# A fused decoder layer: cross attention rebuilt as (P ctx) Wv with row and column groups, weights centred by products, and every expert on the normalised input

## The chip, the cores and the metric

The kernel runs on the 8 cores of one Trainium2 chip. Each core computes half of one of four sequences, 128 of its 256 rows, alone: there is no traffic between cores. The metric is the time of the slowest core in microseconds (us).

## What is computed

Everything is float32. For x (4, 256, 128) and a context ctx (4, 1601, 64), three pre-norm sublayers are added to x:

```
x = x + selfattn(layernorm(x))          # 8 heads of 16, causal; scores + head_scales * (q.dir)(k.dir); @ w_out
q = layernorm(x) @ Wq + bq;  k = ctx @ Wk + bk;  v = ctx @ Wv + bv
x = x + softmax(q k^T) @ v              # one head of 128, 1601 keys, no mask, no output product
h = layernorm(x)
w = top 2 of 8 of sigmoid(h @ gate_w + bias), normalised to sum 1
out = 0.1 * (shared(h) + sum_e w_e * expert_e(h))   # each: gelu(h @ up + b) @ down + b, 128 -> 512 -> 128
x = x + out / (max |out| + 1e-6)
```

All nine experts (eight and the shared one) are computed for all rows.

## The kernel before

The code is written per engine: PE (TensorE), ACT (ScalarE), DVE (VectorE), POOL (GpSimd) and SP (which issues DMAs) each run their own list in program order, and named semaphores (`wait_ge`, `then_inc`) connect the lists. So an instruction that waits holds back all behind it on its engine. A core has eight PSUM banks of 512 columns, four called `scores` and four called `upper`.

**Head** (L361 to L431). PE issues 38 bf16 products of zeros (`busy(WARM_START)`), then the masks. DVE takes mean and variance of x, PE turns the means, DVE subtracts them from the transposed x (`xcT`). The power -1/2 for every layernorm (`rstd_of`, L317) is on POOL. PE turns rstd, ACT copies it to `rstdT`, DVE scales q (two halves, by `head_mask`) and k (two halves). Head scores are products of 32 rows, four heads in four row groups. After each batch DVE takes the maximum of two heads, ACT the exponential of each head, PE turns the probabilities, DVE and ACT copy them to SBUF (`probsT`), and `sum_heads` multiplies by the values in 32-column groups.

**Weights**. During this stage DVE centres w_out and Wv (subtracts each row's mean and keeps it as a column 0, so V = 129 columns) and works out b2 = Wk bq by a product and a sum (L780 to L793). PE computes w2 = Wq Wk^T (L491).

**Residuals.** x1 = x0 + oT^T wout (DVE, L801, from `x1_bank`); the centred transposed part `x2cT` comes by a second product. ACT takes the sum of squares (`sum_squares`, L612), POOL the power, PE turns it, and DVE makes `qx` in two passes: times rstd, plus b2 (L808, L809).

**Cross attention** (L477 to L556, L811 to L853). The values vx = ctx Wv of all 13 key tiles are computed by PE in its waits (`context_values`, scheduled by `WAITING`) and copied out by ACT. Scores run over the 1601 keys in four runs (`RUNS`). The first two runs (`EARLY = 2`) take the exponential with their own maximum, the other two with the maximum over all; `rescale` and the sum of exponentials correct for that at the end, in three DVE passes that add three partial sums to x (`x2`). For each run: ACT exponential, PE turns of each tile (`turn_run`), a copy to `cprobsT`, PE products with vx (`sum_run`).

**Experts** (L563 to L603). x2 is turned to `x3cT`. `up(0)` uses it unscaled, before rstd is there; DVE then scales the result (`pre`, L863). From x3T (normalised) on, PE runs gate, up(1), and then up(e+2), down(e) in turn. A stage is four products of 128x128. ACT takes the gelu of each tile, DVE adds each expert's result with its weight `mix`, the last product adds the sum to the shared expert's.

## Time and profile before

| what | value |
|---|---|
| time, median of 3 runs | 51.78 us (51.73 to 51.88) |
| profiled execution | 51.89 us, span 50.1 us |
| spans of the eight cores | 49.1 to 50.1 us |
| busy share: PE, DVE, ACT, POOL | 89%, 56%, 52%, 12% |
| data moved by one core | 6.86 MB |

The span runs from the first to the last instruction of the slowest core, core 1; the rest of the profiled time lies around it. PE's share includes products of zeros that only keep it running. Times of instructions below are on core 1, counted from the start of its span.

### The profile page before, as it was taken

How to read it: one execution, taken by the hardware profiler on the slowest of the kernel's cores; microseconds unless marked ns; L12 is line 12 of the kernel's file. 1: busy time of each engine (PE TensorE's matmuls, PEld its weight loads, DVE VectorE, ACT ScalarE, POOL GpSimd, SP SyncE). 2: the span in 40 equal slices, each digit the busy share in tenths (PEclk: the TensorE clock that was granted, in tenths of full speed). 3: DMA queues.
4: the chain of work that ended last, by engine and by line, in shares of the span. 5: the costliest groups of instructions: out<-in, count | busy, mean ns of one | idle time of the engine just before them, and what ended most of it. 6: DMA issues, size and time to landing. Idle time of an engine off the chain costs nothing.

```text
span 50.1 us, 1069 instructions; the slowest of 8 cores (49.1 to 50.1 us)
## 1 busy us (share of the span) xinstructions
PE 44.8 (89%) x386; PEld 38.9 (78%) x386; DVE 28.1 (56%) x95; ACT 26.1 (52%) x86; POOL 5.8 (12%) x19
## 2 busy tenths in 40 slices
PE   2999999999999999999999929999999999999500
PEld 2999497478677799944999719999999999999300
DVE  0921837399759940428987452607898535318330
ACT  0901132479925229546978732399955954772000
POOL 4700280000000004000000031290000000000000
PEclk9999999999999999999999999999999999999999
DMA  0279989999899989997721000000000000000001
GB/s 0 10 247 265 271 240 257 277 314 334 294 304 366 392 314 334 334 303 211 199 110 31 0 0 0 0 7 0 0 0 0 0 0 0 0 13 0 0 0 52
DMA packets 1669, 6.86 MB, mean 137 GB/s; under 512 B 320, under 2 KB 960, under 8 KB 1280
## 3 DMA queue, kind: packets, MB, share of 16 engines
q1 hardware_dynamic: 1520, 6.60, 44.3%
q10 hardware_dynamic: 144, 0.20, 1.1%
q8 instruction: 3, 0.05, 0.4%
q14 instruction: 2, 0.02, 0.1%
HBM read 6.73 MB, written 0.07 MB: 136 GB/s over the span
## 4 chain that ended last, share of the span: by engine, by line
PE 80%; DVE 12%; issue 2%; ACT 1%; DVEq 0%
PE scores L572 17%; PE upper L587 16%; PE upper L359 9%; PE scores L516 5%; DVE nmax L757 5%; PE scores L448 5%; PE scores L481 4%; PE scores L538 4%; PE upper L526 3%; PE upper L538 2%; PE scores L436 2%; PE scores L366 2%; PE upper L481 2%; PE scores L406 1%; DVE probsT L763 1%
## 5 line engine op out<-in xcount | busy, mean ns | idle before, releaser
L706 ACT ACTIVATE hid<-scores,ffn_in 128x128 f32<-128x128 f32 x32 | 8.9, 374 | 3.1 <-PE scores L572 3.1
L587 PE MATMUL upper<-expert_in,hid 128*128 128x128 f32 x72 | 9.2, 275 | 0.0
L587 PEld LDWEIGHTS upper<-expert_in,hid 128*128 128x128 f32 x72 | 8.6, 192 | 0.0
L572 PE MATMUL scores<-x3T,expert_in 128*128 128x128 f32 x64 | 8.4, 276 | 0.0
L572 PEld LDWEIGHTS scores<-x3T,expert_in 128*128 128x128 f32 x64 | 7.7, 192 | 0.0
L359 PE MATMUL upper<-zeros 128*128 128x128 bf16 x40 | 4.5, 309 | 1.0 <-DVE zeros L720 1.0
L899 DVE SCALAR_TENSOR_TENSOR acc<-upper,mix,acc 128x128 f32<-128x128 f32 x8 | 2.8, 351 | 4.0 <-PE upper L587 3.9
L359 PEld LDWEIGHTS upper<-zeros 128*128 128x128 bf16 x40 | 4.2, 146 | 1.0 <-DVE zeros L720 1.0
L320 POOL TENSOR_TENSOR rstd<-var_eps,minus_half 128x1 f32<-128x1 f32 (+1 forms) x3 | 1.8, 606 | 24.9 <-ACT squares L615 21.5
L813 DVE TENSOR_REDUCE run_nmax<-scores 128x1 f32<-128x512 f32 (+2 forms) x4 | 2.2, 572 | 1.5 <-PE scores L516 1.5
L516 PE MATMUL scores<-cT,qx 128*128 128x512 f32 (+2 forms) x8 | 2.9, 499 | 0.0
L481 PE MATMUL scores<-wv,cT 65*128 65x129 f32 x18 | 2.7, 275 | 0.0
L436 PE MATMUL scores<-ident,probs 128*128 128x128 f32 x16 | 2.6, 281 | 0.0
L895 DVE SCALAR_TENSOR_TENSOR acc<-down_b_in,mix,acc 128x128 f32<-128x128 f32 x7 | 2.5, 352 | 0.2
L763 DVE COPY probsT<-scores 128x512 f32<-128x512 f32 x3 | 2.1, 688 | 0.9 <-PE scores L436 0.9
L448 PE MATMUL scores<-probsT,v 128*32 128x128 f32 x32 | 2.5, 279 | 0.1
L516 PEld LDWEIGHTS scores<-cT,qx 128*128 128x128 f32 x8 | 1.4, 190 | 1.2 <-issue 1.0
L481 PEld LDWEIGHTS scores<-wv,cT 65*128 65x128 f32 x18 | 2.4, 194 | 0.0
L636 ACT ACTIVATE probs<-scores,nmax 128x256 f32<-128x256 f32 x4 | 1.8, 472 | 0.9 <-DVE nmax L757 0.9
L538 PE MATMUL scores<-vx,cprobsT 128*128 128x129 f32 x16 | 2.1, 274 | 0.0
L448 PEld LDWEIGHTS scores<-probsT,v 128*32 128x32 f32 x32 | 1.5, 109 | 0.7 <-issue 0.3
L526 PE MATMUL upper<-ident,cprobs 128*128 128x128 f32 (+1 forms) x13 | 2.0, 279 | 0.0
(159 smaller groups left out, 75.2 us busy)
## 6 DMA issues: line engine op xcount, KB each, us to landing
expert_in<-expert_w SPq DMA_DIRECT2D x3, 1536.0 KB, 15.7
down_b_in<-down_b SPq DMA_DIRECT2D x1, 576.0 KB, 21.7
cT<-ctxT SPq DMA_DIRECT2D x1, 400.2 KB, 7.0
cross_in<-cross_pack SPq DMA_DIRECT2D x1, 384.0 KB, 5.3
key_in<-key_pack ACTq DMA_DIRECT2D x1, 192.5 KB, 4.3
qv_in<-qv_pack SPq DMA_DIRECT2D x1, 129.0 KB, 3.8
x_in<-x_pack SPq DMA_DIRECT2D x1, 128.5 KB, 4.1
xT_in<-xT SPq DMA_DIRECT2D x1, 128.0 KB, 4.1
```

What stands on the lines that cost most here:

```text
L359: mm(prod[:, 0:P], zeros[:], zeros[:], start=True, stop=True)
L436: last = tr(bank[:, at + t * P:at + (t + 1) * P], probs[:, ORDER[n], t * P:(t + 1) * P], ident[:])
L448: last = mm(heads_bank[rows, :], head_values(t, h), probsT[:, h, t * P:(t + 1) * P], start=(h % 2 == 0 and t == 0), stop=(h % 2 == 1 and t ...
L481: last = mm(vx_bank[group][0:m, at:at + V], cT[0:KD + 1, j * P:j * P + m], wv[:], start=True, stop=True)
L516: mm(run_scores(i), qx[:], cT[:, lo:hi], start=True, stop=True).then_inc(cscore_filled, 1)
L526: last = tr(bank[0:m, n * P:(n + 1) * P], cprobs[:, j * P:j * P + m], ident[:])
L538: product = mm(bank, cprobsT[0:m, j, :], vx[0:m, j, :], start=(j == first), stop=(j == last))
L572: last = mm(scores[:, at:at + P], up_in(e, i), x3T[:] if e else x3cT[:], start=True, stop=True)
L587: last = mm(bank, hid[:, e % 4, i, :], down_in(e, i), start=(i == 0), stop=(e < E and i == IT - 1))
L706: a.activation(hid[:, e % 4, i, :], scores[:, at:at + P] if e else pre[:, i, :], ACT.Gelu, bias=ff("up_b")[:, e * IT + i:e * IT + i + 1]). ...
L763: d.tensor_copy(probsT[:, a:b + 1:b - a, :], turned_bank[n][:].rearrange("p (a k) -> p a k", a=2)).then_inc(probsT_ready[n], 1)
L899: last = d.scalar_tensor_tensor(out=acc[:], in0=down_bank[e % 3][:, 0:C], scalar=mix[:, e:e + 1], in1=acc[:], op0=ALU.mult, op1=ALU.add)
```

## The change

- **Centring.** A matrix `centre` (identity minus 1/128, with a column of 1/128 ahead) is built on POOL. x, w_out, Wv and Wq Wk^T are centred or extended by products with it, and DVE's statistics of weights go. x itself, with the residual, is added in PSUM by products (`own_x`), and the sum of squares reads PSUM.
- **Head.** q and k are copied unscaled by ACT (`q_raw`, `k_raw`) ahead of rstd; DVE then scales straight from PSUM's rstd: half of q, all of k, the other half of q. The other half of x comes by a DMA of its own on ACT's queue.
- **Cross attention.** ctxT is stored on two halves of the partitions (7 tiles below, 6 above) and ctx a second time as rows (`ctx_in`, 416 KB). b2's part of the scores is written first by products with b2 (`bias_tiles`), then qx's is added (`score_tiles`), each on 64 rows, low and high half in turn. One early step holds tiles 0 to 2 and 7 to 9, with one maximum and one exponential of 768 columns; the rest take the maximum over all. Turned probabilities multiply ctx rows into 64-column groups (`sum_keys`, alternately), and only the result is multiplied by Wv. `rescale` is a power on POOL of the difference of true maxima, for which PE computes two columns `c` (qx and bq against bk) that ACT copies. The values vx, their copies and the DVE passes on x2 go.
- **Experts.** All nine take x3T; `pre` goes; the first four ups stand ahead of the first down.
- **Queues.** down_b's DMA moves ahead of the last group of experts, ctx's stands behind ctxT's. The early probabilities are copied by DVE, the last two groups by ACT behind rescaleT.

The diff, cut to its core (blocks in the order PE's head, PE, ACT, DVE; `bank(n, lo, hi)` is a stretch of PSUM bank n, `turned_column` a transpose of a broadcast column):

```diff
-RUNS = [(0, 4), (4, 8), (8, 11), (11, KT)]
-EARLY = 2
-SECOND = range(2, 4)
-KEYS = [(a * P, min(b * P, NK)) for a, b in RUNS]
+LOW = 7
+EARLY_TILES = ((0, 3), (7, 10))
+REST_TILES = ((3, 7), (10, KT))
+EARLY = EARLY_TILES[0][1]
+ORDER_KEYS = [j for some in (*EARLY_TILES, *REST_TILES[::-1]) for j in range(*some)]
+REST_HIGH = 2 * EARLY
+REST_LOW = REST_HIGH + KT - REST_TILES[1][0]
...
-WARM_START = 38
+WARM_START = 30
+WARM_RSTD = 4
 WARM_SCORES = 10
-WARM_TURNS = [5, 6, 4]
+WARM_TURNS = 3
+WARM_CROSS = 6
+WARM_LAST = 14
...
+        TURNS = [(0, EARLY, 0), (EARLY, REST_HIGH, 1), (REST_HIGH, REST_LOW, 3), (REST_LOW, REST_LOW + 2, 0),
+                 (REST_LOW + 2, KT, 1)]
...
+            g.memset(root_eps[:], math.sqrt(C * EPS))
+            g.memset(centre[:, 0:1], 1.0 / C)
+            link(g.memset(centre[:, 1:V], -1.0 / C))
+            diagonal(centre[:, 1:V], ALU.not_equal, 1.0 - 1.0 / C).then_inc(centre_ready, 1)
...
+            pe.wait_ge(centre_ready, 1)
+            pe.wait_ge(xT_loaded, 16)
+            mm(bank(4, 0, T), centre[:, 1:V], xT_in[:], start=True, stop=True).then_inc(xc_filled, 1)
...
+            pe.wait_ge(wkg_ready, 1)
+            mm(bank(7, 0, T), wkg[:], xcT[:], start=True, stop=True).then_inc(k_filled, 1)
+            busy(bank(5, 0, P), WARM_RSTD)
...
+            def own_x(to):
+                mm(to[:, 0:V], xT_in[:, 0:P], centre[:], start=True, stop=False)
+                mm(to[:, V:], ident[:], root_eps[:], start=False, stop=False)
...
+            pe.wait_ge(probs_ready, 3)
+            pe.wait_ge(cross_loaded, 16)
+            mm(wout_bank, cf("woutT"), centre[:], start=True, stop=True)
+            mm(w2_bank, cf("wqT"), cf("wkT_twice_bk"), start=True, stop=True)
+            turn_two(1)
+            mm(b2_bank, cf("wkT_twice_bk")[:, 0:P], cf("bq"), start=True, stop=True).then_inc(weights_filled, 1)
+            own_x(x1_bank)
+            turn_two(2)
+            turn_head(6, last_bank[0]).then_inc(probs_turned, 1)
...
+            mm(wv_bank, cf("wvT_twice"), centre[:], start=True, stop=True).then_inc(wv_filled, 1)
+            pe.wait_ge(b2_ready, 1)
             pe.wait_ge(wout_ready, 1)
             pe.wait_ge(oT_ready, 1)
-            mm(x1_bank, oT[:], wout[:], start=True, stop=True).then_inc(x1_filled, 1)
-            mm(turn[0][:, 0:P], wout[:, 1:V], oT[:], start=True, stop=True).then_inc(norm_turned, 1)
-            context_values(WAITING["centred"])
+            mm(x1_bank[:, 0:V], oT[:], wout[:], start=False, stop=True).then_inc(x1_filled, 1)
+            mm(x2c_bank, wout[:, 1:V], oT[:], start=True, stop=True).then_inc(x2c_filled, 1)
...
+            def bias_tiles(some, high, to):
+                half = slice(high * KD, (high + 1) * KD)
+                mm(tile_scores(some, to), b2[half, :].to_broadcast([KD, P]), tile_keys(some, high),
+                   start=True, stop=False)
+            def score_tiles(some, high, to):
+                half = slice(high * KD, (high + 1) * KD)
+                return mm(tile_scores(some, to), qx[half, :], tile_keys(some, high), start=False, stop=True)
...
+            pe.wait_ge(cT_loaded, 16)
+            for high in range(2):
+                bias_tiles(EARLY_TILES[high], high, early_bank[high])
...
+            mm(qx_bank, w2[:, 0:P], x2cT[:], start=True, stop=True).then_inc(qx_filled, 1)
             pe.wait_ge(rstd_ready, 2)
-            tr(prod[:, 0:P], rstd[:, 1, 0:1].to_broadcast([P, P]), ident[:]).then_inc(rstd_turned, 1)
-            context_values(WAITING["query"])
+            turned_column(qx_rstd_bank, rstd[:, 1, 0:1]).then_inc(rstd_turned, 1)
+            for high in range(2):
+                bias_tiles(REST_TILES[high], high, rest_bank[high])
             pe.wait_ge(qx_ready, 1)
-            for i, (lo, hi) in enumerate(KEYS):
-                if i < 2:
-                    pe.wait_ge(vx_ready, i + 2)
-                mm(run_scores(i), qx[:], cT[:, lo:hi], start=True, stop=True).then_inc(cscore_filled, 1)
+            for high in range(2):
+                last = score_tiles(EARLY_TILES[high], high, early_bank[high])
+            last.then_inc(cscore_filled, 1)
+            for high in range(2):
+                score_tiles(REST_TILES[high], high, rest_bank[high]).then_inc(cscore_filled, 1)
+            mm(c_bank[:, 0:1], x2cT[:], w2[:, P:V], start=True, stop=True)
+            mm(c_bank[:, 1:2], cf("bq").to_broadcast([P, P]), cf("wkT_twice_bk")[:, C:], start=True, stop=True
+               ).then_inc(c_filled, 1)
+            pe.wait_ge(wv_ready, 1)
+            own_x(x2_bank)
+            mm(x2_bank[:, 0:V], oT[:], wout[:], start=False, stop=False)
+            mm(x2_bank[:, 0:V], cf("bv").to_broadcast([P, P]), centre[:], start=False, stop=False)
...
+            def sum_keys(to, places, start, stop):
+                for i in places:
+                    group, m = (i - places[0]) % 2, tile_rows(ORDER_KEYS[i])
+                    last = mm(to[group * KD:(group + 1) * KD, :], ctx_in[0:m, ORDER_KEYS[i], :], cprobsT[0:m, i, :],
+                              start=start and i < places[0] + 2, stop=stop and i >= places[-1] - 1)
+                return last
+            pe.wait_ge(c_ready, 1)
+            busy(bank(0, 0, P), WARM_CROSS)
+            turn_keys(0, 1)
+            turn_keys(1, 1)
+            turn_keys(2, 2)
+            pe.wait_ge(ctx_loaded, 16)
+            pe.wait_ge(cprobsT_ready[0], 1)
+            sum_keys(early_sum_bank, range(0, EARLY), True, False)
+            pe.wait_ge(cprobsT_ready[1], 1)
+            turn_keys(3, 3)
+            turn_keys(4, 3)
+            sum_keys(early_sum_bank, range(EARLY, REST_HIGH), False, True).then_inc(early_filled, 1)
+            pe.wait_ge(rescale_ready, 1)
+            turned_column(rescale_bank, rescale[:]).then_inc(rescale_turned, 1)
+            pe.wait_ge(cprobsT_ready[2], 1)
+            sum_keys(context_bank, range(REST_HIGH, REST_LOW), True, False)
+            pe.wait_ge(crden_ready, 1)
+            pe.wait_ge(rescaleT_ready, 1)
+            turned_column(crden_bank, crden[:]).then_inc(crden_turned, 1)
+            pe.wait_ge(cprobsT_ready[3], 1)
+            sum_keys(context_bank, range(REST_LOW, REST_LOW + 2), False, False)
+            pe.wait_ge(cprobsT_ready[4], 1)
+            sum_keys(context_bank, range(REST_LOW + 2, KT), False, False)
+            pe.wait_ge(early_sum_ready, 1)
+            mm(context_bank, ident[:], early_sum[:], start=False, stop=True).then_inc(context_filled, 1)
+            pe.wait_ge(context_ready, 1)
+            mm(x3_bank, wv[:, 1:V], context[:], start=True, stop=False)
+            mm(x3_bank, centre[:, 1:V], cf("bv").to_broadcast([P, P]), start=False, stop=True).then_inc(x3_filled, 1)
+            mm(x2_bank[:, 0:V], context[:], wv[:], start=False, stop=True).then_inc(x2_filled, 1)
...
+            busy(bank(0, 0, P), WARM_LAST)
+            pe.wait_ge(rstd_ready, 3)
+            turned_column(x3_rstd_bank, rstd[:, 2, 0:1]).then_inc(rstd_turned, 1)
+            busy(bank(0, 0, P), WARM_TURNS)
+            pe.wait_ge(x3T_ready, 1)
             up(0)
             pe.wait_ge(ffn_loaded, 16)
-            pe.wait_ge(x3T_ready, 1)
             mm(gate_bank, x3T[:], ff("gate_w"), start=True, stop=True).then_inc(gate_filled, 1)
             up(1)
+            up(2)
+            up(3)
...
+            copy(w2[:], w2_bank, math.sqrt(C)).then_inc(w2_ready, 1)
+            copy(b2[:], b2_bank).then_inc(b2_ready, 1)
...
+            act.wait_ge(x1_filled, 1)
+            sum_squares(1, x1_bank)
...
+            copy(qx_raw[:], qx_bank).then_inc(raw_ready, 1)
+            act.wait_ge(wv_filled, 1)
+            copy(wv[:], wv_bank).then_inc(wv_ready, 1)
+            act.wait_ge(c_filled, 1)
+            copy(c_parts[:], c_bank).then_inc(c_ready, 1)
+            act.wait_ge(early_max_ready, 1)
+            a.activation(cprobs[:, 0:2 * EARLY * P].rearrange("p (b k) -> p b k", b=2),
+                         two_banks(early_bank[0], EARLY * P), ACT.Exp, bias=step_nmax[:, 0:1],
+                         accum_out=cden[:, 0:1]).then_inc(cprobs_ready, 1)
+            act.wait_ge(cmax_ready, 1)
+            for n, (high, place) in enumerate(((1, REST_HIGH), (0, REST_LOW))):
+                scores = tile_scores(REST_TILES[high], rest_bank[high])
+                a.activation(cprobs[:, place * P:place * P + scores.shape[1]], scores, ACT.Exp, bias=cnmax[:, 0:1],
+                             accum_out=cden[:, n + 1:n + 2]).then_inc(cprobs_ready, 1)
+            act.wait_ge(rescale_turned, 1)
+            copy(rescaleT[:], rescale_bank).then_inc(rescaleT_ready, 1)
+            for n in (3, 4):
+                lo, hi, at = TURNS[n]
+                act.wait_ge(cprobs_turned, n + 1)
+                copy(cprobsT[:, lo:hi, :].rearrange("p j k -> p (j k)"), bank(at, 0, (hi - lo) * P)
+                     ).then_inc(cprobsT_ready[n], 1)
+            act.wait_ge(crden_turned, 1)
+            copy(crdenT[:], crden_bank).then_inc(crdenT_ready, 1)
...
-                if e == 0:
-                    act.wait_ge(pre_ready, 1)
-                else:
-                    act.wait_ge(up_filled, e + 1)
+                act.wait_ge(up_filled, e + 1)
...
+            def scale_q(j):
+                d.scalar_tensor_tensor(out=q[:, j, :], in0=q_raw[:], scalar=qf("head_mask")[:, j:j + 1],
+                                       in1=bank(5, 0, P), op0=ALU.mult, op1=ALU.mult).then_inc(q_ready, 1)
+            dve.wait_ge(qv_loaded, 16)
+            dve.wait_ge(q_raw_ready, 1)
+            dve.wait_ge(rstd_turned, 1)
+            scale_q(0)
+            dve.wait_ge(k_raw_ready, 1)
+            d.tensor_tensor(k[:], k_raw[:], bank(5, 0, T), ALU.mult).then_inc(k_ready, 1)
+            scale_q(1)
...
-            d.bn_stats(bn[0:KD + 1, 1, :], wv_bv)
...
-            for dst, src, mean, ready in ((wv, wv_bv, wv_mean[:, 0:1], wv_ready),
-                                          (wout, cf("wout"), wout_mean[:, 0:1], wout_ready),
-                                          (x0, xf("x_own"), mean_var[:, 0, 0:1], x0_ready)):
-                d.tensor_copy(dst[:, 0:1], mean)
-                d.tensor_scalar(dst[:, 1:V], src, mean, None, ALU.subtract).then_inc(ready, 1)
-            link(d.tensor_tensor(bq_wk[:], cf("wk_bk"), cf("bq"), ALU.mult))
-            d.tensor_reduce(b2[:], bq_wk[:], X, ALU.add)
...
-            d.tensor_tensor(x1[:, 0:V], x1_bank, x0[:], ALU.add).then_inc(x1_ready, 1)
...
+            dve.wait_ge(cscore_filled, 1)
+            d.tensor_reduce(step_nmax[:, 0:1], two_banks(early_bank[0], EARLY * P), XY, ALU.max, negate=True
+                            ).then_inc(early_max_ready, 1)
+            for high in range(2):
+                dve.wait_ge(cscore_filled, 2 + high)
+                last = d.tensor_reduce(step_nmax[:, 1 + high:2 + high], tile_scores(REST_TILES[high], rest_bank[high]),
+                                       X, ALU.max, negate=True)
             link(last)
+            d.tensor_reduce(cnmax[:], step_nmax[:], X, ALU.min).then_inc(cmax_ready, 1)
...
+            link(d.scalar_tensor_tensor(out=den_sum[:], in0=cden[:, 0:1], scalar=rescale[:, 0:1], in1=cden[:, 1:2],
+                                        op0=ALU.mult, op1=ALU.add))
+            link(d.tensor_tensor(den_sum[:], den_sum[:], cden[:, 2:3], ALU.add))
+            d.reciprocal(crden[:], den_sum[:]).then_inc(crden_ready, 1)
+            dve.wait_ge(rescaleT_ready, 1)
+            dve.wait_ge(early_filled, 1)
+            d.tensor_tensor(early_sum[:], early_sum_bank, rescaleT[:], ALU.mult).then_inc(early_sum_ready, 1)
+            dve.wait_ge(crdenT_ready, 1)
+            dve.wait_ge(context_filled, 1)
+            d.tensor_tensor(context[:], context_bank, crdenT[:], ALU.mult).then_inc(context_ready, 1)
+            dve.wait_ge(x3_filled, 1)
+            d.tensor_tensor(x3cT[:], x3_bank, x2cT[:], ALU.add).then_inc(x3cT_ready, 1)
...
-            d.tensor_tensor(pre[:], scores[:, 0:BANK].rearrange("p (i t) -> p i t", i=IT),
-                            rstdT[:, 0:P].unsqueeze(1).to_broadcast([P, IT, P]), ALU.mult
-                            ).then_inc(pre_ready, 1)
```

## Rows read from the trace of the kernel before

**Rows 1.** Page: busy time (share of the span), busy tenths in 40 slices, DMA issues
```profile
PE 44.8 (89%) x386; PEld 38.9 (78%) x386; DVE 28.1 (56%) x95; ACT 26.1 (52%) x86; POOL 5.8 (12%) x19
...
PE   2999999999999999999999929999999999999500
...
DMA  0279989999899989997721000000000000000001
...
xT_in<-xT SPq DMA_DIRECT2D x1, 128.0 KB, 4.1
```

**Rows 2.** Mean granted TensorE clock of the slowest core
```profile
core 1: 50.1 us, clock 1.000
```

**Rows 3.** Timeline of the head: start us, us, engine line operation
```profile
0.99 4.23 PE L359 MATMUL upper<-zeros 128*128 128x128 bf16 x38 [0.99 <-DVE zeros L720]
...
1.17 0.42 SPq L289 DMA_DIRECT2D xT_in<-xT  x1
...
7.40 0.38 ACT L610 ACTIVATE rstdT<-upper 128x256 f32<-128x256 f32 x1
...
7.82 0.61 DVE L748 SCALAR_TENSOR_TENSOR q<-upper,qv_in,rstdT 128x128 f32<-128x128 f32 x2 [0.84 <-ACT rstdT L610]
...
8.34 0.48 DVE L753 TENSOR_TENSOR k<-upper,rstdT 128x128 f32<-128x128 f32 x2
...
8.87 0.71 PE L406 MATMUL scores<-k,q 32*128 32x256 f32 x8
```

**Rows 4.** Timeline, head sums to the product with w_out
```profile
13.50 0.51 ACT L636 ACTIVATE probs<-upper,nmax 128x256 f32<-128x256 f32 x1
...
16.52 0.28 ACT L610 ACTIVATE rdenT<-upper 128x128 f32<-128x128 f32 x1 [0.56 <-PE upper L470]
...
17.43 0.28 DVE L796 TENSOR_TENSOR oT<-scores,rdenT 128x128 f32<-128x128 f32 x1
...
17.86 0.46 PE L497 MATMUL scores<-wout,oT 128*128 128x129 f32 x2
```

**Rows 5.** Timeline, second layernorm
```profile
18.36 0.29 DVE L801 TENSOR_TENSOR x<-scores,x 128x129 f32<-128x129 f32 x1 [0.64 <-PE scores L497]
...
18.69 0.31 ACT L615 ACTIVATE squares<-x 128x129 f32<-128x129 f32 x1 [0.90 <-DVE x L801]
...
19.24 0.55 POOL L320 TENSOR_TENSOR rstd<-var_eps,minus_half 128x1 f32<-128x1 f32 x1 [11.63 <-ACT squares L615]
...
20.27 0.29 DVE L808 TENSOR_TENSOR qx<-qx_raw,upper 128x128 f32<-128x128 f32 x1 [1.40 <-PE upper L508]
...
20.60 0.29 DVE L809 TENSOR_SCALAR qx<-qx,b 128x128 f32<-128x128 f32 x1
```

**Rows 6.** Timeline, first part of cross attention
```profile
21.12 2.85 PE L516 MATMUL scores<-cT,qx 128*128 128x512 f32 x8
...
22.18 0.69 DVE L813 TENSOR_REDUCE run_nmax<-scores 128x1 f32<-128x512 f32 x1 [1.29 <-PE scores L516]
...
22.90 0.69 ACT L677 ACTIVATE cprobs<-scores,run_nmax 128x512 f32<-128x512 f32 x1 [1.04 <-DVE run_nmax L813]
...
23.83 0.63 PE L526 MATMUL upper<-ident,cprobs 128*128 128x128 f32 x4
```

**Rows 7.** Timeline, third layernorm and the last product
```profile
29.20 0.31 ACT L615 ACTIVATE squares<-x 128x129 f32<-128x129 f32 x1 [0.68 <-DVE x L852]
...
30.02 0.46 PE L572 MATMUL scores<-x3cT,expert_in 128*128 128x128 f32 x2 [0.47 <-DVE x3cT L856]
...
30.72 0.29 DVE L859 SCALAR_TENSOR_TENSOR x3T<-x3cT,upper 128x128 f32<-128x128 f32 x1 [0.85 <-PE upper L577]
...
46.64 0.39 PE L592 MATMUL upper<-acc,ident 128*128 128x128 f32 x2
```

**Rows 8.** Chain that ended last: start us, us, engine line
```profile
14.33 0.56 PE scores L448 x8
...
33.40 0.89 PE upper L587 x8
```

More of the change, by code:

```diff
@@ L186, in decoder_half @@
         mix = sb("mix", [P, E])
-        pre = sb("pre", [P, IT, P])
         hid = sb("hid", [P, 4, IT, P])
@@ L657, in _ @@
-            keep_values(0)
-            act.wait_ge(qx_filled, 1)
-            a.activation(qx_raw[:], turn[1][:, 0:P], ACT.Copy, scale=math.sqrt(C)).then_inc(raw_ready, 1)
-            keep_values(1)
-            for n in range(2, LATE):
-                keep_values(n)
-            def keep_run(i):
-                lo, hi = RUNS[i] if i else (0, SECOND[0])
-                act.wait_ge(cprobs_turned, i + 1)
-                copy(cprobsT[:, lo:hi, :].rearrange("p j k -> p (j k)"), run_bank[i][:, 0:(hi - lo) * P]
-                     ).then_inc(cprobsT_ready[i], 1)
```

534 lines of the change are left out of this document (195 added, 339 removed).

## The prediction

> **What bounds the kernel now.** I read the page first. Its busy shares show TensorE (PE) busy for 89% of the span of 50.1 us [rows 1, 2], but a share is a mean over stages, so the next view is the chain of work that ended last and then the timeline, stage by stage. The timeline divides at five points for which every engine waits: first head scores at 8.87 [rows 3], the product with w_out at 17.86 [rows 4], first key scores at 21.12 [rows 6], the squares of the second residual at 29.20 and the normalised x3T, whose 0.29 us begin at 30.72, at 31.01 [rows 7]. From there to the end PE is the bound: in the chain each stage of four f32 products takes 0.89 us, 0.223 a product, without a gap [rows 8], and the last product stands at 46.64 [rows 7]. Before x3T the stages are chains through DVE, ACT and POOL, with PE filling the waits. The reader should see that a product removed counts only where PE is what the next engine waits for, and that each extra pass from PE to DVE and back costs its latencies in full.
>
> The profiled execution took 51.89 us: its span of 50.1 and 1.8 around it, which I keep. It is 0.11 above the median of the three runs; I add the sum to the median.
>
> **Head, to the first scores.** Centring by statistics and a DVE subtraction becomes one product of 256 columns (two of 128: 0.45 us) that waits for xT, issued at 1.17 [rows 3] and landed 4.1 us later, at 5.3 [rows 1]; some 60 KB less stand ahead of it. At the start 38 fills take 4.23 us, 0.111 for 128 columns of bf16 [rows 3]: that is the 1.2 GHz level, though the mean granted clock reads 1.000 [rows 2]. 30 fills end at 4.3, so PE idles about a microsecond before xT comes. The new chain is xc product, ACT copy (0.38 for 256 columns), wkg product and copy, k product, four fills, rstd's transposes, then on DVE half of q (0.31) and k (0.42, an estimate from two halves in 0.48). Today DVE does both halves of q (0.61) and k behind ACT's copy of rstd [rows 3]: 0.7 us of that chain goes, but rstd's transposes move behind the k product. With the products at the upper level this gives first scores at 8.6; with the first of them at the lower level (xc 0.9, masks doubled) 9.15. I take the middle, 8.87: **0.0, from -0.3 to +0.3**. The extra memsets on POOL end before rstd's input exists, so they are hidden; without that cover they cost under 0.6.
>
> **Head sums to the product with w_out.** The eight exponentials bound the first part (the last starts at 13.50 [rows 4]) and stay. Behind the turns PE then has eight, six and two head products; today's batch of four (8 instructions) holds the chain for 0.56, 0.14 a product [rows 8]. From the turn of head seven at about 14.35: 1.1, a turn 0.3, 0.85, the turn of rden 0.15, 0.3, ending at 17.0 to 17.2. Today oT begins only at 17.43 [rows 4], for DVE is held by the means and centring of w_out, Wv and x and by b2; those twelve DVE instructions go. But PE now waits for b2 ahead of that product, and ACT reaches b2 only after w_out, rden and w2: 0.28 for rden [rows 4], as much for w2, 0.2 for b2, behind rden's turn at 16.8: 17.55. So the product starts at 17.55, not 17.86: **-0.3, from -0.6 to 0.0**. rden's broadcast goes from DVE to POOL, where no row has it; between nothing and the 0.55 of POOL's pow [rows 5] I take 0.4, and it has about 1 us of room before its turn.
>
> **To the key scores.** With x's own part added by PE, the DVE addition (0.29 and 0.05 of wait) leaves the path, and with the bias in the scores so does the second DVE pass on qx (0.33 from start to start) [rows 5]. From the product's start S: squares S+0.45, POOL's power S+1.0 to S+1.55, turn S+1.6, qx S+2.05 to S+2.35. But in PE's queue the bias products of the late keys (512 and 321 columns) stand before the wait for qx: S+1.75 and 0.86 us with both row groups side by side, to S+2.65. At full width all 1601 columns take 2.85 us with their last result [rows 6]. The nearest row for row groups is the head scores: four of 256 columns in 0.71 with the last result, where one after another they would need 1.78 [rows 3]; so I take side by side. First scores at S+2.65 against today's S+3.26: **-0.6, from -0.8 to +0.2** (the last if the groups run in turn, when early bias 1.3 and late bias 1.4 both delay).
>
> **Cross attention.** Today 8.08 us from the first key scores (U) to the squares [rows 6, 7]. After, from U:
> - Early scores, 2x384 columns side by side, reach DVE at U+0.9. Their maximum, 0.69 for 512 columns [rows 6], is an estimated 0.97 for 768: U+1.9.
> - ACT may not start the exponential then. In its queue stands the wait for c_filled, and PE issues c only behind all late scores (U+1.6): product U+2.0, ACT's copy U+2.4. This wait of 0.5 is not in the words of the change. The exponential of 768, from 0.69 at 512 [rows 6] and 0.38 at 256 [rows 3], is an estimated 0.95; its sum reaches PE 0.24 after its end, as today (22.90 and 0.69, to 23.83). Turns start at U+3.6, today at U+2.7 [rows 6].
> - PE then: nine turns at 0.14 (four in 0.63 with the last result [rows 6]) to U+4.9; three context products of 64 columns at 0.14 to 5.3; four turns 5.95; three products 6.4; rescale's turn 6.6; three products 7.05. ACT copies rescaleT after that turn (6.85 to 7.15) and only behind it, in the same queue, the last two groups of turned probabilities, long since in PSUM: 0.38 each, to 7.9. Their products end at 8.25, the identity product at 8.5.
> - The tail is new: DVE's context U+8.7 to 9.0, then the wv, bv and x2 products in PE's order, 3 x 0.22 and 0.2 to their reader: squares at U+9.8. Today one DVE pass follows the last sum.
>
> That is 9.8 against 8.08: **+1.7**. Removed are 13 value products (2.9 us at 0.223), 1.2 us of scores, 1.1 of sums; but the value products lie almost all in PE's waits ahead of the scores, so they are worth little on the path. The lower end is -0.8 (PE alone bounds it, below), the upper +2.4 (groups in turn). POOL's chain to rescale (two tensor_scalar, a subtraction, a pow) begins at U+3.3; at nothing to 0.55 each it ends between U+3.9 and U+5.6, ahead of its use at 6.4; later than that, it delays ACT's copies one for one.
>
> A batch on two 32-column groups takes 0.56, where four products ideally side by side would take 0.45 [rows 8]; the sum uses the row. The Trainium skill (TensorEngine Tiling (Array Packing), Key Properties) says that changing the tiling mode drains the engine; the trace agrees, if the 0.11 is that drain, and by this rule the new code, which alternates turns and sums, pays it at every change. By the same page's Theoretical Speedup, up to twice for 64 columns, an estimate for the batches would be 0.4 us less in all.
>
> **Experts.** Today up(0) runs on x3cT before rstd is there, from 30.02 [rows 7], and `pre` scales it; the unbroken run after x3T holds 8 up and 9 down stages. After, all nine ups follow x3T: one more stage of 0.89 [rows 8]. **+0.9**, at least 0.85, for nothing else can fill that slot, and squares, power, turn and x3T (29.20 to 31.01 [rows 7]) stay as long. ACT and the mix have room: the gate comes one stage later, three stages before its first use. The fills (14 and 3) end before rstd and x3T do.
>
> DMA: cross_pack loses 126 KB, ctxT gains 48 and the new ctx has 416: 340 KB more ahead of the experts, 1.1 us at 300 GB/s. Today the DMA engines are quiet from 27.5 us [rows 1], the first expert is wanted at 30.02 and the last group much later. At nothing; if that cover is gone, 1.1 at most.
>
> **Sum.** 0.0 - 0.3 - 0.6 + 1.7 + 0.9 = +1.7 us; 51.78 + 1.7 = **53.5 us**.
>
> **Rivals.**
> 1. PE bounds the cross attention (faster). For it: PE is at 9 tenths in every slice from 21 to 28.7 us [rows 1]. Then what PE loses counts: scores -1.2, sums -1.1, the late value product -0.2; the tail adds 1.2 and the identity and two turns 0.5. 8.08 becomes 7.3, and the whole is 0.0 - 0.3 - 0.6 - 0.8 + 0.9 = -0.8: 51.0. It decides from a cross stage of 8.1 downward. Against it: ACT's waits for c and rescaleT, which PE cannot shorten. Doubling by groups, as the page says, belongs to this case. 0.13.
> 2. Half way: groups gain more than the rows show and half of ACT's waits fall under other work. Cross +0.9: 52.7. 0.22.
> 3. The idle microsecond before xT keeps PE at the 1.2 GHz level through k, and the row groups run in turn: head +0.3, key scores +0.6 more: 54.4. For it: the fills at 0.111. Against: the head scores' 0.71. 0.12.
> 4. It goes as summed: 53.5, own range 53.0 to 54.0. 0.47.
> 5. Small terms cancel and nothing changes: 51.8. 0.06.
>
> **Numbers.** A measurement can tell 0.3%, 0.16 us, from no change. Faster is case 1, 0.13; same is case 5, 0.06; slower is the rest, 0.81. The range takes cases 2 and 4 and nearly all of 3: 51.9 to 54.4, with 0.15 below it and 0.05 above.
>
> **What would show it.** First scores near 8.9, the w_out product near 17.55, key scores 20.2, the first turn of keys 23.8 with ACT held until its copy of c, ACT's last two copies of cprobsT only after rescaleT, squares near 30.0, x3T near 31.8 with nine up stages behind it, span 51.8. I am wrong if the cross stage takes 8.1 or less, or if x3T stands before 31.0.

## The result: 3.8 us slower, twice the predicted loss

| | kernel before | kernel after |
|---|---|---|
| median (range), 4 runs each | 51.80 us (51.73 to 51.88) | 55.59 us (55.31 to 55.79) |
| ratio after to before | | 1.073 [1.068, 1.078] |
| profiled execution; its span | 51.89; 50.1 | 55.31; 53.5 |

The direction was right and the size was not: +3.8 where +1.7 stood, outside the range of 51.9 to 54.4. (Ratios and intervals leave out an execution in which one die ran over 1% longer at a lower granted clock, or that took over 1.5% more than the kernel's fastest; that leaves two of the four of before_fills30 and one of the four of before_all_norm, too few for an interval, and three of the five of after_xT_first.) What to look at first are the cores of the profiled execution, span and mean granted TensorE clock:

```profile
core 0: 51.8 us, clock 1.000
core 1: 52.1 us, clock 1.000
core 2: 53.5 us, clock 0.996
```

The metric is the slowest core, and here one core is more than a microsecond behind the rest; in each of the four runs one to three cores were at 53.4 to 54.0 and the others at 50.8 to 52.5. The page of the slowest core:

```profile
PE 46.3 (86%) x399; PEld 38.8 (72%) x399; DVE 22.2 (41%) x70; ACT 24.7 (46%) x85; POOL 8.3 (15%) x29
...
PE   2992799699999999999999696899999999999600
```

DVE lost 5.9 us of work and POOL gained 2.5 [rows 1]. PE has a new gap in the fourth digit (4.0 to 5.4 us) and others in the 23rd and 25th (29.4 to 30.8 and 32.1 to 33.4, around the tail of the cross stage).

Once the first head scores stand, all cores of the kernel before, and all of the kernel after, agree in the length of every stage to 0.02 us. So the stages can be compared between any cores, and what differs from core to core is the head alone. The table gives, in us, how long each stage took on the slowest core of either kernel, from one milestone to the next; the left column of before is [rows 3 to 7].

| stage | before | after | measured | predicted |
|---|---|---|---|---|
| to first head scores | 8.87 | 10.58 | +1.71 | 0.0 |
| to the product with w_out | 8.99 | 8.29 | -0.70 | -0.3 |
| to first key scores | 3.26 | 2.64 | -0.62 | -0.6 |
| to squares of the second residual | 8.08 | 10.25 | +2.17 | +1.7 |
| to x3T | 1.52 | 1.55 | +0.03 | 0.0 |
| to the last product | 15.92 | 16.75 | +0.83 | +0.9 |
| sum | 46.64 | 50.06 | +3.42 | +1.7 |

The sum is 3.42, as between the two profiled executions; the medians are 3.79 apart, because the profiled execution of after was its fastest (55.31) and that of before its slowest (51.89). All behind the head comes to +1.71, the predicted total, but by luck: the stage to w_out gained 0.4 more than predicted and cross attention lost 0.5 more. The head was to cost nothing and cost as much again. The timeline of the head of core 2 (start, duration, engine, line), TensorE and the two DVE steps:

```profile
0.98 3.38 PE L380 MATMUL banks<-zeros 128*128 128x128 bf16 x30 [0.98 <-DVE zeros L727]
...
5.68 1.19 PE L396 MATMUL banks<-xT_in,centre 128*128 128x256 f32 x2 [1.32 <-DMA xT_in<-xT]
...
6.67 0.64 PE L392 MATMUL banks<-masks,identb 128*128 128x256 bf16 x2
...
7.95 0.64 PE L407 MATMUL banks<-xcT,qv_in 128*128 128x128 f32 x2
8.38 0.80 PE L409 MATMUL banks<-xcT,wkg 128*128 128x256 f32 x2
9.01 0.39 PE L380 MATMUL banks<-zeros 128*128 128x128 bf16 x4
...
9.76 0.35 DVE L745 SCALAR_TENSOR_TENSOR q<-q_raw,qv_in,banks 128x128 f32<-128x128 f32 x1 [3.66 <-PE banks L385]
10.02 0.41 DVE L753 TENSOR_TENSOR k<-k_raw,banks 128x256 f32<-128x256 f32 x1
...
10.58 0.71 PE L423 MATMUL banks<-k,q 32*128 32x256 f32 x8 [0.52 <-DVE k L753]
```

The same products on core 0, which did not fall behind:

```profile
0.98 3.28 PE L380 MATMUL banks<-zeros 128*128 128x128 bf16 x30 [0.98 <-DVE zeros L727]
5.21 0.67 PE L396 MATMUL banks<-xT_in,centre 128*128 128x256 f32 x2 [0.95 <-DMA xT_in<-xT]
5.72 0.38 PE L392 MATMUL banks<-masks,identb 128*128 128x256 bf16 x2
...
6.45 0.46 PE L407 MATMUL banks<-xcT,qv_in 128*128 128x128 f32 x2
6.74 0.65 PE L409 MATMUL banks<-xcT,wkg 128*128 128x256 f32 x2
```

On core 2 thirty fills take 3.38 us, all at the 1.2 GHz level; PE then idles 1.32 us, and everything up to the k product stays at that level (xc 1.19, two mask products 0.64); the k product, 0.80 where core 0 has 0.65, is the last that it touches. On core 0 the last fills are already faster (3.28 in all), and after an idle of 0.95 the same products take 0.67 and 0.38. From the start of the xc product to the scores it is 4.90 us on core 2 and 3.59 (5.21 to 8.80) on core 0. The level is read here from the durations, for the granted clock on record is 1.00 in this stretch of core 2 too; on core 4 of the experiment after_xT_first, where the record shows 0.50, the same four fills take 0.63 and the product with Wq and the k product 0.80 and 1.06.

A gap alone does not decide it. Core 1 ran its thirty fills in the same 3.38 us, idled 1.18, and had the upper level:

```profile
5.54 0.67 PE L396 MATMUL banks<-xT_in,centre 128*128 128x256 f32 x2 [1.18 <-DMA xT_in<-xT]
```

On cores 3, 5 and 6 xT landed early, PE did not idle (0.08 at most), and the lower level ended within the second pair of mask products, with scores at 8.64 to 9.16.

The chain that ended last, through the cross stage of core 2 (start, duration):

```profile
21.97 1.50 PE banks L509 x7
...
25.01 0.34 PE banks L380 x6
25.35 1.01 PE banks L542 x9
26.45 0.62 PE banks L549 x6
27.07 0.59 PE banks L542 x4
27.66 0.58 PE banks L549 x6
28.24 0.25 PE banks L385
28.49 0.58 PE banks L549 x6
29.07 0.25 PE banks L385
29.33 0.59 PE banks L549 x8
29.91 0.43 PE banks L578 x2
30.44 0.30 DVE context L810
30.79 0.49 PE banks L581 x2
...
31.76 0.38 ACT squares L635 x2
```

The chain stays on PE from the scores to the identity product (L578), each step following the one before: the path of this stage is PE's own queue. ACT is nearly as late at the turns; here it waits until c is there:

```profile
24.05 0.17 ACT L631 ACTIVATE c_parts<-banks 128x2 f32<-128x2 f32 x1 [2.75 <-PE banks L528]
24.12 0.90 ACT L682 ACTIVATE cprobs<-banks,step_nmax 128x768 f32<-128x768 f32 x1
```

### The profile page after: what moved, and what is told of

The parts are those of the page before. It is cut to its first block, busy times and chain, and to the rows that moved or that the text cites. A ratio compares the mean times of both kernels' runs of the same rounds, so it can differ in the third digit from the quotient of the medians.

```text
span 53.5 us, 1082 instructions; the slowest of 8 cores (51.6 to 53.5 us)
## 1 busy us (share of the span) xinstructions
PE 46.3 (86%) x399; PEld 38.8 (72%) x399; DVE 22.2 (41%) x70; ACT 24.7 (46%) x85; POOL 8.3 (15%) x29
## 4 chain that ended last, share of the span: by engine, by line
PE 78%; DMA 8%; DVE 4%; issue 2%; POOL 1%; ACT 1%; SPq 1%; DVEq 0%; POOLq 0%
PE banks L591 16%; PE banks L601 15%; DMA xT_in<-xT 8%; PE banks L549 4%; PE banks L447 4%; PE banks L504 4%; PE banks L458 3%; PE banks L542 3%; PE banks L509 3%; PE banks L392 3%; PE banks L423 3%; PE banks L380 2%; PE banks L396 2%; PE banks L385 2%; PE banks L464 1%
## 5 line engine op out<-in xcount | busy, mean ns | idle before, releaser
L713 ACT ACTIVATE hid<-banks,ffn_in 128x128 f32<-128x128 f32 x36 | 10.0, 379 | 6.7 <-PE banks L591 6.7
L591 PE MATMUL banks<-x3T,expert_in 128*128 128x128 f32 x72 | 9.3, 278 | 0.3 <-DVE x3T L816 0.3
L601 PE MATMUL banks<-expert_in,hid 128*128 128x128 f32 x72 | 9.0, 275 | 0.0
L591 PEld LDWEIGHTS banks<-x3T,expert_in 128*128 128x128 f32 x72 | 8.6, 192 | 0.5 <-DVE x3T L816 0.5
L601 PEld LDWEIGHTS banks<-expert_in,hid 128*128 128x128 f32 x72 | 8.5, 192 | 0.0
L380 PE MATMUL banks<-zeros 128*128 128x128 bf16 x67 | 6.3, 261 | 1.0 <-DVE zeros L727 1.0
L380 PEld LDWEIGHTS banks<-zeros 128*128 128x128 bf16 x67 | 5.6, 121 | 1.5 <-DVE zeros L727 1.0
L849 DVE SCALAR_TENSOR_TENSOR acc<-banks,mix,acc 128x128 f32<-128x128 f32 x8 | 2.8, 351 | 4.4 <-PE banks L601 4.3
L661 ACT ACTIVATE probs<-banks,nmax 128x256 f32<-128x256 f32 x8 | 3.7, 484 | 1.2 <-DVE nmax L758 1.2
L758 DVE TENSOR_REDUCE nmax<-banks 128x2 f32<-128x512 f32 x4 | 2.6, 687 | 0.6 <-PE banks L423 0.6
```

The lines of the kernel that those rows point to most:

```text
L380: last = mm(to, zeros[:], zeros[:, 0:to.shape[1]], start=True, stop=True)
L591: last = mm(bank(e % 4, i * P, (i + 1) * P), up_in(e, i), x3T[:], start=True, stop=True)
L601: last = mm(to, hid[:, e % 4, i, :], down_in(e, i), start=(i == 0), stop=(e < E and i == IT - 1))
L661: a.activation(probs[:, h, :], score(h), ACT.Exp, bias=nmax[:, n:n + 1], accum_out=den1[:, h:h + 1]).then_inc(probs_ready, 1)
L713: a.activation(hid[:, e % 4, i, :], bank(e % 4, i * P, (i + 1) * P), ACT.Gelu, bias=ff("up_b")[:, e * IT + i:e * IT + i + 1]).then_inc(hid ...
L758: d.tensor_reduce(nmax[:, 2 * n:2 * n + 2], two_scores[n], X, ALU.max, negate=True).then_inc(max_ready, 1)
```

## Experiments

They come in the order in which they were run. "Scores" below is the start of the first head scores.

**More fills in the kernel after.** One number: PE idles less before xT.

```
-    WARM_START = 30
+    WARM_START = 42
```

> The changed kernel with 42 fills at the start instead of 30, so that they end at about 5.6 us, when xT lands. Theory 1 (the idle microsecond of PE keeps one or two cores at the 1.2 GHz level through the head): no core has its first scores near 10.6; all lie between 8.6 and 9.5, and the time falls from 55.6 to 53.7 to 54.1. Theory 2 (the core is late because its xT came late): first scores of the slowest core stay above 10, time within 0.3 of 55.6.

Measured: 54.44 us (54.14 to 54.53), ratio to before 1.048 [1.042, 1.054]; spans 52.0 to 52.7 with no core behind. Theory 1 holds, though the time is 0.3 above its range. On five cores the fills run to 5.43 with xT already there, on three they wait for xT until 5.51 to 5.64, and the scores stand at 9.10 to 9.73: later than on the other seven cores of after (8.64 to 9.37), earlier than on core 2 (10.58). In after eight of 32 cores had spans of 53.4 and more, here none of 32 is above 52.7. So the late core is worth 1.15 us of the 3.8, net of what the longer fills cost. This run alone does not tell the gap behind 30 fills from their number. But in the three profiles below that have 30 fills and xT first, hence no gap behind them, the k product is at the upper level on 23 of 24 cores, and on the 24th it stands behind another gap.

**Fewer fills in the kernel before.** The converse.

```
-    WARM_START = 38
+    WARM_START = 30
```

> The kernel before with 30 fills instead of 38, nothing else. Theory 1: PE idles from 4.3 to about 5, some core stays at the 1.2 GHz level longer, and its head is 0.5 to 1.5 us later: 52.3 to 53.3. Theory 2 (only the wait for xT and the new head matter): 51.8 within 0.2.

Measured: 52.56 us (51.7 to 53.2), no interval. Seven cores have scores at 7.82 to 8.48, a little earlier than with 38 (7.85 to 8.88). Core 7 stands at 9.31, and its timeline shows the lower level up to its k products, which begin at 7.94:

```profile
0.99 3.38 PE L359 MATMUL upper<-zeros 128*128 128x128 bf16 x30 [0.99 <-DVE zeros L720]
5.10 0.59 PE L366 MATMUL scores<-masks,identb 128*128 128x256 bf16 x2 [0.73 <-ACT masks L610]
...
7.51 0.63 PE L393 MATMUL upper<-xcT,qv_in 128*128 128x128 f32 x2
```

So a core can be late with fewer fills and nothing else of the change, by less than in after. The evidence is thin: the slowest spans are 50.5, 49.7, 50.6 and 51.0, where of seventeen executions of the kernel before fourteen have 49.6 to 50.2, two 50.7 and one 55.6. And the lower level lasts long with 38 fills too: on cores 1 and 7 of before, without a gap to speak of (0.10 and 0), both pairs of mask products are at it, and their scores are the latest, 8.87 and 8.88.

**All nine experts on normalised x, in the kernel before.**

```
-                    last = mm(scores[:, at:at + P], up_in(e, i),
-                              x3T[:] if e else x3cT[:], start=True, stop=True)
...
+                    last = mm(scores[:, at:at + P], up_in(e, i), x3T[:], start=True, stop=True)
...
+            pe.wait_ge(x3T_ready, 1)
             up(0)
             pe.wait_ge(ffn_loaded, 16)
-            pe.wait_ge(x3T_ready, 1)
```

> The kernel before with all nine up stages on x3T, the unscaled first stage and its scaling taken out. My term: one more stage after x3T, +0.9, so 52.7. Rival (the tail hides it, or the first stage was held by something else): 51.8 to 52.1.

Measured: x3T to last product 16.75 on seven cores where before has 15.92: +0.83, as after has. The lowest time, 52.55, is 0.75 above before's 51.80, so the stage of 0.89 is paid nearly in full. The other three (53.44 to 55.87) have one to four cores with a granted clock of 0.937 to 0.967. The profile shows one of them, core 0:

```profile
31.32 3.56 PE L570 MATMUL scores<-x3T,expert_in 128*128 128x128 f32 x16
```

The same sixteen products take 2.03 on core 1, and the granted clock of core 0 is 0.50 from 32 to 34 us; its stretch from x3T to the last product is 18.38. Without up(0) there, and without fills in its place, PE idles 0.52, 0.74 and 0.46 us between the last sum and the first stage. All eight cores idle so, and one of them fell to the lower level. The changed kernel has 14 and 3 fills in those waits, and no core of its profile was slow there. That the idling is the reason is not tested.

**oT ahead of DVE's preparations, in the kernel before.** The centring of x and the sums of b2 move behind oT; the centring of w_out and Wv stays ahead of it.

```
-            link(d.tensor_tensor(bq_wk[:], cf("wk_bk"), cf("bq"), ALU.mult))
-            d.tensor_reduce(b2[:], bq_wk[:], X, ALU.add)
             dve.wait_ge(rdenT_ready, 1)
             dve.wait_ge(sum_filled, 1)
             d.tensor_tensor(oT[:], heads_bank, rdenT[:], ALU.mult).then_inc(oT_ready, 1)
+            d.tensor_copy(x0[:, 0:1], mean_var[:, 0, 0:1])
+            d.tensor_scalar(x0[:, 1:V], xf("x_own"), mean_var[:, 0, 0:1], None, ALU.subtract).then_inc(x0_ready, 1)
...
```

> The kernel before with x0 and b2 worked out by DVE after the product oT instead of ahead of it. If DVE's preparation holds oT (it began at 17.43, its inputs were there near 17.1): oT 0.3 us earlier, 51.5, faster than both kernels. If oT waits for the last head products anyway: 51.8.

Measured: 51.67 us, 0.998 [0.995, 1.001]: no difference. Counted from the first scores, oT starts 0.25 us sooner, but the product with w_out only 0.10 and the key scores 0.18: PE has value products queued in front. DVE's work was a hold on oT, but taking it off alone is worth little while those products stand.

**xT issued first, in the kernel after.**

```
-            sp.dma_start(x_in[:], x_pack).then_inc(x_loaded, 16)
             sp.dma_start(xT_in[:], xT).then_inc(xT_loaded, 16)
+            sp.dma_start(x_in[:], x_pack).then_inc(x_loaded, 16)
```

> The changed kernel with the DMA of xT issued ahead of the small one of x. If the head after is bound by xT's landing at 5.2 to 5.7 (rstd is ready at 4.7, x at 2.9): xT lands near 4, first scores at 7.8 to 8.4 on most cores, and with less idle of PE no core is at the lower level beyond 7: time 53.2 to 53.8. If the landing is set by the bandwidth that all transfers share, whatever their order: first scores as in the changed kernel, 55.3 to 55.8.

Measured: 54.14 us (53.67 to 55.89), 1.039 [1.031, 1.046]. The xc product stands at 4.04 to 4.15 on all cores, where after has 4.15 to 4.44 on three and 5.21 to 5.68 on five. But the scores come at 8.52 to 9.24 on seven cores, not at 7.8 to 8.4: the wait for xT isn't what sets them, it only moves. The lower level now covers xc on six of the seven and the first mask products, or some of them, on five, and the product with Wq stands behind qv_pack, which lands at 5.46 to 6.57. Core 4 is later for another reason, qv_pack landed at 7.51:

```profile
5.36 0.38 PE L392 MATMUL banks<-masks,identb 128*128 128x256 bf16 x2
7.55 0.80 PE L407 MATMUL banks<-xcT,qv_in 128*128 128x128 f32 x2 [1.81 <-DMA qv_in<-qv_pack]
...
8.99 0.63 PE L380 MATMUL banks<-zeros 128*128 128x128 bf16 x4
```

PE had reached the upper level (0.38), idled 1.81 us, and was at the lower one behind it (four fills in 0.63, against 0.39; granted clock 0.50 from 7.5 to 9.5). The scores stand at 11.01 on it. It is one core of one profile; of the other four executions one more has such cores, two of them, with spans of 53.9 and 54.1.

**ACT's exponential no longer waits for c**, on top of xT first; c's bank is moved, ACT copies it behind the exponential, and the six fills ahead of the turns go.

```
-            act.wait_ge(c_filled, 1)
-            copy(c_parts[:], c_bank).then_inc(c_ready, 1)
             act.wait_ge(early_max_ready, 1)
...
+            act.wait_ge(c_filled, 1)
+            copy(c_parts[:], c_bank).then_inc(c_ready, 1)
             act.wait_ge(cmax_ready, 1)
...
-            pe.wait_ge(c_ready, 1)
-            busy(bank(0, 0, P), WARM_CROSS)
```

> As after_xT_first, and ACT copies c behind the early exponential, c stands in a part of a bank that the turns don't write, and PE's wait for it and the six fills are gone. Theory A (ACT's wait for c holds the exponential and so everything): from the first key scores to the first turn 3.2 instead of 3.67 us, the squares at 9.8 instead of 10.25. Theory B (PE's own queue of c, x and bias products, done at 25.0, is as late as ACT): 3.35 to 3.5 and the squares at 10.0 or later.

Measured, one run: 53.69 us. The wait is gone (the exponential follows the maximum by 0.1 us), and the turns start 3.34 us behind the key scores instead of 3.67, the squares 9.89 instead of 10.25. That lies between the two theories. PE's queue holds the turns just as well: the last own product ends and they follow at once. What was gained is the length of the six fills (0.34 in after's chain). In after ACT's sum for the turns was there at 25.10, and the turns start at 25.18, straight behind the fills. So either edit alone should have gained under 0.1, which is worked out from the rows and not run.

```profile
22.33 0.90 ACT L677 ACTIVATE cprobs<-banks,step_nmax 128x768 f32<-128x768 f32 x1 [2.37 <-DVE step_nmax L777]
...
23.29 0.39 PE L535 MATMUL banks<-centre,cross_in 128*128 128x129 f32 x2
...
23.51 1.22 PE L542 MATMUL banks<-ident,cprobs 128*128 128x128 f32 x9
```

**The two early batches of context products joined.** All thirteen turns first, then six products, with xT first.

```
-            sum_keys(early_sum_bank, range(0, EARLY), True, False)
             pe.wait_ge(cprobsT_ready[1], 1)
...
             turn_keys(4, 3)
+            sum_keys(early_sum_bank, range(0, EARLY), True, False)
```

> As after_xT_first, and the first two batches of context products are one, behind the last turns, so two changes of shape fewer. If each change of shape costs PE some 0.15 us: squares 0.2 to 0.3 earlier than 10.25 from the key scores. If the batches cost what their products cost: no change, within 0.05.

Measured, one run: 54.42 us, squares +10.29, 0.04 later, as the second theory has it, but not for its reason. The twelve instructions take 1.02 us in one batch:

```profile
25.41 0.83 PE banks L542 x4
26.25 1.02 PE banks L549 x12
```

Two batches of six instructions took 0.62 and 0.58, so 0.18 is saved, and the four turns, which now wait for DVE's copies of the probabilities, take 0.83 instead of 0.59 and give it back.

**x in a transfer of its own, in the kernel before.** x's own half comes alone, as in after, and the scale mask is built on the core.

```
-X_PACK = [("x_own", C), ("x_other", C), ("seen", 1)]
+X_PACK = [("x_own", C), ("seen", 1)]
...
+            act.dma_start(x_other[:], x_rest).then_inc(other_loaded, 16)
```

> The kernel before with only the change's loading of x: own half and mask column in one small DMA, the other half on ACT's queue, a key pack without the scale matrix (the scale goes into dirs and head_mask). If the head before is bound by x's landing (3.8 to 4.9) and not by xT: first scores 0.3 to 0.7 earlier and 51.2 to 51.5. If xT or the key pack binds it: 51.7 to 51.9.

Measured: 51.87 us, 1.000 [0.997, 1.004]. x is there at 2.8 to 3.2 instead of 3.8 to 4.9, and the scores at 8.08 to 8.75 as before (7.85 to 8.88): the key pack, now behind the new transfer in ACT's queue, lands at 4.07 to 5.91 instead of 3.94 to 5.05, and the lower level covers the first mask products as it did. That x comes sooner is worth nothing by itself.

**Context products at full width**, in after with 42 fills; the context is padded with 64 zero columns and each product is one pass of 128.

```
-    last = mm(to[group * KD:(group + 1) * KD, :], ctx_in[0:m, ORDER_KEYS[i], :], cprobsT[0:m, i, :],
+    last = mm(to, ctx_in[0:m, ORDER_KEYS[i], :], cprobsT[0:m, i, :],
...
```

> The changed kernel with 42 fills and with the context rows padded by zeros to 128 columns, so that each of the 13 context products uses the whole array and no column groups are left; 416 KB more are loaded. Theory A (in a group the products run one after another at 0.223 us and each batch pays 0.13 around it: five batches, 2.34 us): 13 at full width take 2.90 without that price, so the squares stand 0.45 to 0.6 us later after the key scores, at 10.7 to 10.85 instead of 10.25. Theory B (two groups halve the products, 1.45 us and more saved): 11.3 or later. Theory C (the changes of shape cost as much as the groups give): 10.2 to 10.35.

Measured, one run: 54.62 us; squares +10.51, 0.26 later than with column groups, between theory C (10.2 to 10.35) and theory A (10.7 to 10.85). Its chain shows why so little:

```profile
25.50 0.91 PE banks L549 x6
26.40 0.44 PE banks L542 x4
26.84 0.67 PE banks L549 x6
27.51 0.11 PE banks L385
...
28.40 1.02 PE banks L549 x8
29.42 0.24 PE banks L578 x2
```

The products take 3.27 us instead of 2.37. But what follows them is cheaper: four turns 0.44 and not 0.59, single turns 0.11 and not 0.25, the identity product 0.24 and not 0.43. That returns 0.62 of the 0.90, and 0.28 is left.

**The x2 product first in the tail**, with 42 fills and ACT's wait removed.

```
+            mm(x2_bank[:, 0:V], context[:], wv[:], start=False, stop=True).then_inc(x2_filled, 1)
             mm(x3_bank, wv[:, 1:V], context[:], start=True, stop=False)
...
-            mm(x2_bank[:, 0:V], context[:], wv[:], start=False, stop=True).then_inc(x2_filled, 1)
```

> The changed kernel with 42 fills, c copied behind the early exponential (without PE's wait and six fills, as run before), and the product for x2 ahead of the two for x3T in the tail. If the squares wait only for the third product of the tail: 0.45 us earlier, at 9.45 from the key scores; x3T 1.55 after them as before. If x3cT then is late: x3T 1.6 to 1.8 after the squares.

Measured, one run: 53.48 us; squares +9.44 against 9.89: the 0.45 of two products, in full.

**up(0) on x3cT again**, as the kernel before has it, on top of that; the 14 and 3 fills go.

```
+            up(0)
             pe.wait_ge(x3T_ready, 1)
-            up(0)
+            up(1)
...
+            d.tensor_tensor(pre[:], bank(0).rearrange("p (i t) -> p i t", i=IT),
```

> As after_x2_first, and the first up stage runs on the unnormalised x3cT ahead of rstd and is scaled by DVE, as in the kernel before; the gate's product stands behind the second stage. If the one stage is what the experts' part lost: the last product 15.9 to 16.0 us after x3T instead of 16.75, and the time 0.8 us below that of after_x2_first, 52.6 to 53.0.

Measured: 52.85 us (52.74 to 53.13), 1.016 [1.014, 1.019]. x3T to the last product is 15.85 again, but x3T starts 0.24 later, since x3cT now comes behind the x2 product and the turn of rstd stands in the middle of up(0): 0.66 net.

**rstd's turn ahead of the k product**, on top of that; the four fills ahead of that turn go.

```
-            pe.wait_ge(wkg_ready, 1)
-            mm(bank(7, 0, T), wkg[:], xcT[:], start=True, stop=True).then_inc(k_filled, 1)
-            busy(bank(5, 0, P), WARM_RSTD)
             pe.wait_ge(ident_ready, 1)
             pe.wait_ge(rstd_ready, 1)
...
             last.then_inc(rstd_turned, 1)
+            pe.wait_ge(wkg_ready, 1)
+            mm(bank(7, 0, T), wkg[:], xcT[:], start=True, stop=True).then_inc(k_filled, 1)
```

> As after_up0_raw, and in the head the turns of rstd stand ahead of the k product and its four fills (rstd is ready at 4.8, long before). If this order is what makes the new head longer than the old one: first scores 0.3 to 0.5 us earlier, 8.6 to 9.2 on all cores, and 52.2 to 52.6. If the chain of products at the lower clock level binds: no change.

Measured: 52.60 us (52.42 to 52.75), 1.011 [1.007, 1.015]. Scores at 8.01 to 9.38, where after_up0_raw has 8.96 to 9.77; of two cores with the xc product at 5.22 and 5.24 the first is at 8.96, this one at 8.59. So rstd behind k, with its four fills, was worth about 0.4. The intervals of the two times overlap, so the gain is read from the milestones. This is the best form of the changed kernel, 3.0 us below it, and still slower than before.

## Why the prediction was wrong

**The head is the step that failed**: "0.0, from -0.3 to +0.3" on the slowest core, measured +1.71. Its pieces were seen: the fills at the 1.2 GHz level, about a microsecond of idle (1.32 measured), xT at 5.3 (5.55), 9.15 with the first products at the lower level. Two things were wrong. I let the lower level reach the xc and mask products only, while on core 2 it lasted into the k product, and xc took 1.19 and not 0.9; and I took the middle of two levels, as for a mean core, where the slower one needs to be on only one of eight cores to set the time, and one to three cores were late in each of the four runs. The 42 fills put a price on it, 1.15 us; in the kernel before, 30 fills also went with a late core, of 9.31 against 8.88. Only the profiled core is known to be late for its clock; the late cores of the other three executions have no timeline. The rest of the head, some 0.5 to 0.8 on the other cores, is partly rstd's turn behind k with its fills (0.4, after_rstd_early). For the remainder no experiment stands; more product columns before the k product, xc among them, are argued and not shown. The fills have a price too: in after_rstd_early the three latest cores, 9.25 to 9.38, are those on which 42 fills ran to 5.43.

The range did not allow for this. It ended at 54.4, the very time of rival 3, and left 0.05 above it; 0.15 below it is also less than the 0.19 of rivals 1 and 5, both of which lie there.

**Head sums to w_out**: -0.70, below even the lower bound of -0.6. I had PE wait for b2. It was ready at 18.32, before oT at 18.43 and not behind it: oT waited for the last head sums. And I priced the first head sums, eight products, at 0.14 each, 1.1 together; sixteen instructions took 0.57, as did the next twelve.

```profile
16.00 0.57 PE banks L458 x16
16.57 0.37 PE banks L447 x2
16.94 0.57 PE banks L458 x12
...
17.77 0.55 PE banks L458 x4
```

POOL's broadcast took 0.29, not 0.4, and was hidden. That removing DVE's passes is the source is not shown: before_oT_first got 0.10 at this milestone from reordering alone, because PE's value products stood in front, and these went too in the change.

**To the key scores**: -0.62 against -0.6. The early bias stood as two row groups side by side: four instructions in 0.92 with the last result, where in turn they would need 1.37 (an estimate, 768 of the 1601 columns that take 2.85 [rows 6]). That speaks against this part of rival 3. PE's queue set the moment, with the late bias ahead of qx, as written.

**Cross attention**: +2.17 against +1.7. The turns began at 3.67 (3.6 predicted) and ACT did wait for c (copy at 24.05, exponential at 24.12, the maximum done at 23.63). Yet that wait was not the bound alone: without it and without the six fills behind it, which the sum left out, 0.33 was gained. The first scores reached DVE at 1.16, not 0.9. The mis-sized term is the context products: three of 64 columns at 0.42 took 0.58; four, in two pairs, took the same 0.59, as if two in one column group ran one after the other and only the other group's beside them. At the end of the third batch PE stood at 7.56 behind the key scores, where 7.05 was written. The wait for rescaleT ahead of ACT's last copies, which the sum made decisive from there to 7.9, did not bind: PE went on with crden's turn (not in the sum, 0.25), the last products and the identity product to 8.83 (written 8.5), and the tail took 1.42 (1.3). So one wrong wait hid part of the mis-sized products. The tail alone could be bettered by 0.45.

The Trainium skill (TensorEngine Tiling (Array Packing), Key Properties) says that a change of the tiling mode drains the engine. The trace agrees: a single turn takes 0.25 between column-group batches and 0.11 between full ones. The Trainium skill (the same page, Theoretical Speedup) gives up to twice for 64 columns. The trace stays below it: 3.27 to 2.37, 1.38 times, and 0.26 us on the path.

**x3T and the experts**: 0.03 and +0.83 against 0.0 and +0.9. before_all_norm shows the latter alone. DMA stayed hidden, as said.

**The rivals.** PE does bound the cross stage, as rival 1 said, but with 10.25 us and not 7.3: a mechanism named right with costs too small. Rival 3 had the right mechanism in the head, at 0.3 of the 1.71 that the head lost.

## What to carry to other kernels

On several cores the time is the slowest one's, so a step with two possible speeds is to be priced at its slower speed on one core, not at the middle; the products behind a gap in the first microseconds were such a step here. Column groups of 64 were far from halving anything here, where three or four products sit between full-width ones: count products per group, and add the change of shape on both sides. Before removing a wait, look at what the next engine has queued for itself: here removing it, with the fills behind it, was worth a third of a microsecond instead of the half that the wait lasted.

## What the runs showed of the hardware

- After the head the cores of one profile repeat every stage to 0.02 us, and their spread lies in the head (up to 11.0 us). The one exception is core 0 of before_all_norm, 18.38 against 16.75 in the experts.
- PE at the upper level (two mask products in 0.38) was at the lower one after 1.81 us idle (0.63 for four fills), on one core. Behind thirty fills in 3.38 us, core 2 of after was at the lower level after 1.32 idle, and core 1 at the upper one after 1.18.
- In 32-column groups of four, eight products took 0.57, six 0.57 and two 0.55. In 64-column groups three and four products took 0.58 and 0.59, and six 1.02.
- POOL: a broadcast copy of 128x128 takes 0.29 (L349), a tensor_scalar of 128x1 0.28 to 0.33, a power of 128x1 0.57 and of 128x8 1.65.
